# Zero rows up to 64 in the row-maxima products of an attention stage

**Profile.** How to read it: one execution, slowest core, us unless ns; L and a number is a source line. 1 busy time by engine, 2 the same in 40 slices (tenths; PEclk the granted TensorE clock), 3 DMA queues, 4 the chain that set the end, 5 groups by cost and what they waited for, 6 DMA issues and landing times.

```text
span 857.7 us, 18856 instructions
## 1 busy us (share of the span) xinstructions
PE 624.4 (73%) x6219; PEld 364.9 (43%) x6220; DVE 477.1 (56%) x1709; ACT 307.1 (36%) x555; POOL 339.3 (40%) x348
## 2 busy tenths in 40 slices
PE   2377279887046898989998999998999415988710
PEld 2243067665012444534444444444545214766600
DVE  6855157666243646445564545556675443866618
ACT  4111067654012343433434334342434214766500
POOL 2777647777410202010010101020075772777750
PEclk9999999999555999888989889896989756999955
DMA  9211533332151605024150504123011153333227
GB/s 267 68 54 53 102 80 110 98 101 75 55 198 48 222 2 206 17 83 140 50 173 2 198 26 137 61 86 112 2 48 41 47 97 71 115 100 103 83 88 246
DMA packets 83352, 82.82 MB, mean 97 GB/s; under 512 B 10374, under 2 KB 74332, under 8 KB 83164
## 3 DMA queue, kind: packets, MB, share of 16 engines
q1 hardware_dynamic: 68508, 55.69, 21.7%
q0 software_dynamic: 10368, 23.15, 8.1%
q10 hardware_dynamic: 4416, 3.16, 1.5%
HBM read 41.92 MB, written 39.99 MB: 96 GB/s over the span
## 4 chain that ended last, share of the span: by engine, by line
PE 45%; POOL 19%; issue 17%; DVE 11%; DMA 5%; ACT 2%; SPq 1%; DVEq 0%; POOLq 0%; ACTq 0%
POOL results_by_token L582 11%; POOL rows_by_expert L549 7%; PE banks L1286 5%; PE banks L1227 5%; PE banks L1236 4%; PE banks L1262 2%; PE banks L1509 2%; PE banks L1413 2%; PE banks L1240 2%; PE banks L1186 2%; DVE x_resident L1127 2%; PE banks L1199 2%; PE banks L1211 2%; PE banks L1264 2%; PE banks L1155 2%
## 5 line engine op out<-in xcount | busy, mean ns | idle before, releaser
L582 POOL DMA_INDIRECT results_by_token<-ysb,goes_to x160 | 159.0, 994 | 73.2 <-issue 47.0
L616 ACT ACTIVATE pT<-banks 128x1536 f32<-128x1536 f32 x64 | 92.8, 1449 | 102.7 <-PE banks L1264 102.7
L799 DVE TENSOR_REDUCE mraw<-banks 128x4 f32<-128x512 f32 x64 | 44.2, 690 | 97.7 <-PE banks L1211 89.5
L720 ACT ACTIVATE pT<-w_experts 128x384 f32 x160 | 74.9, 515 | 54.0 <-DMA tab<-tabc 42.0
L1509 PE MATMUL banks<-xT,pT 128*64 128x128 f32 x1280 | 90.4, 285 | 4.1 <-issue 0.2
L549 POOL DMA_INDIRECT rows_by_expert<-by_token,posi x80 | 77.2, 965 | 28.6 <-issue 23.3
L517 POOL CAST q_parts<-sig 128x512 bf16<-128x512 f32 x7 | 4.2, 606 | 194.5 <-DVE sig L790 194.5
L800 DVE TENSOR_REDUCE mraw<-banks 128x4 f32<-128x1024 f32 x64 | 77.7, 1214 | 0.0
L1509 PEld LDWEIGHTS banks<-xT,pT 128*64 128x64 f32 x1280 | 71.1, 140 | 14.6 <-issue 11.5
L1236 PE MATMUL banks<-q_stack,k_stack 64*128 64x256 bf16 x256 | 76.2, 298 | 0.0
L1489 PE MATMUL banks<-konst_sb,xt 128*128 128x128 f32 x160 | 36.5, 312 | 39.8 <-DMA xt<-rows_by_expert 39.8
(11 more groups left out here) (188 smaller groups left out, 1225.7 us busy)
## 6 DMA issues: line engine op xcount, KB each, us to landing
xt<-rows_by_expert SPq DMA_DIRECT2D x160, 64.5 KB
q_stack<-q_by_part SPq DMA_DIRECT2D x8, 1024.0 KB, 6.5
k_stack<-k_by_part SPq DMA_DIRECT2D x8, 1024.0 KB, 5.5
q_by_part<-q_parts SPq DMA_DIRECT2D x16, 384.0 KB, 3.1
k_by_part<-k_parts SPq DMA_DIRECT2D x16, 384.0 KB, 3.1
yg<-results_by_token POOLq DMA_DIRECT2D x8, 512.0 KB, 4.6
results_by_token<-ysb,goes_to POOLq DMA_INDIRECT x160
x_resident<-in_x SPq DMA_DIRECT2D x8, 256.0 KB, 5.2
```

Source lines behind the costliest of these rows:

```text
L582: pool.indirect_dma_start(out=results_dram, out_offset=bass.IndirectOffsetOnAxis(ap=goes_to[:, 2 * k + i:2 * k + i + 1], axis=0), in_=ysb[ ...
L616: nc.scalar.activation(pT[:, s % 2, :], banks[:, 3:6, :].rearrange("p a q -> p (a q)"), ACT.Exp, scale=SCALE).then_inc(a_exp, 1)
L720: last = nc.scalar.activation(w_tile[:, 2 * k + i, :], w_all[:, bass.ds(experts[key][k % 2 * 2 + i], EW)], ACT.Identity)
```

**Starting point.**

- median of 3 runs: 858.5 us (856.21 to 859.42)
- the profiled execution: 859.37 us, its span 857.7 us
- attention, by the transposes of the maxima: 266 to 674 us of the span
- PE busy: 624.4 us, 73% of the span
- DVE busy: 477.1 us, 56%
- ACT busy: 307.1 us, 36%
- POOL busy: 339.3 us, 40%
- granted TensorE clock, mean: 0.865 of 2.4 GHz

**Computes.**

```python
x = x + 0.5 * ffn(_layernorm(x))
x = x + attn(_layernorm(x))
x = x + 0.5 * ffn(_layernorm(x))

# attn: 16 heads of size 8, causal
qkv = x @ W_attn + b_attn
att = jnp.einsum('bhqd,bhkd->bhqk', q, k) * scale
att = jnp.where(causal[None, None, :, :], att, -jnp.inf)
att = jax.nn.softmax(att, axis=-1)
y = jnp.einsum('bhqk,bhkd->bhqd', att, v)
return y @ W_proj + b_proj

# ffn: 16 experts, each of the 4096 tokens goes to its best 2 of them
logits = xt @ Wg.T + bg
top_vals, top_idx = jax.lax.top_k(logits, 2)
```

**Modification.**

`select`, `mparts` and `mT` get room for 64 rows per half. `mparts` is now a view on the first 8 of 64 columns of `mparts_wide`, which VectorE sets to zero once in the setup; the constants behind `select` have zeros in rows 8 to 63 of each half already. `max_T` multiplies all 64 columns, so the transposes fill 64 rows per half, 56 of them zeros; ScalarE copies 128 partitions and not 72. `less_first` and `less_last` contract over 64 rows. The order and the number of instructions on all engines are the same but for the one memset on VectorE.

```diff
-MAXROWS = HALF + MAXP * GRP
...
-        select = sb("select", [MAXROWS, GRP, P], BF16)
+        select = sb("select", [P, GRP, P], BF16)
...
-        mparts = sb("mparts", [P, QT, MAXP, GRP], BF16)
-        mT = sb("mT", [MAXROWS, 2, QT * P], BF16)
+        mparts_wide = sb("mparts", [P, QT, HALF], BF16)
+        mparts = mparts_wide[:, :, 0:MAXP * GRP].rearrange("p t (a g) -> p t a g", a=MAXP)
+        mT = sb("mT", [P, 2, QT * P], BF16)
...
-                nc.scalar.activation(mT[:, s % 2, :], bank[7][0:MAXROWS, 0:QT * P], ACT.Identity, scale=-1.0).then_inc(a_mT, 1)
+                nc.scalar.activation(mT[:, s % 2, :], bank[7][:, 0:QT * P], ACT.Identity, scale=-1.0).then_inc(a_mT, 1)
...
-                nc.vector.tensor_copy(select[:, :, :].rearrange("p a k -> p (a k)"), kc[0:MAXROWS, K_SEL:K_SEL + GRP * P]).then_inc(s_asetup, 1)
+                nc.vector.tensor_copy(select[:, :, :].rearrange("p a k -> p (a k)"), kc[:, K_SEL:K_SEL + GRP * P]).then_inc(s_asetup, 1)
+                ch.mark(nc.vector.memset(mparts_wide[:, :, :], 0.0))
...
-                        last = nc.tensor.matmul(bank[7][r:r + MAXP * GRP, qt * P:(qt + 1) * P], mparts[:, qt, :, :].rearrange("p a g -> p (a g)"),
+                        last = nc.tensor.matmul(bank[7][r:r + HALF, qt * P:(qt + 1) * P], mparts_wide[:, qt, :],
...
                     r = slot_of(s, g) % 2 * HALF
-                    return slice(r, r + MAXP * GRP)
+                    return slice(r, r + HALF)
```

**Predicted.** TensorE's stream was taken to bound the attention, GpSimd the part after its first scatter. Gains of 44.2 us up to that scatter and 5.1 us after, 49.3 in total, from 859.37 gave 810.1 us; range 801 to 830.

**Outcome.** New time over old: 0.938, so faster.

Time after: 806.4 us median (802.34 to 807.68, 8 runs), before 859.4 us median (856.21 to 860.83, 8 runs). Ratio 0.938, 95% interval 0.936 to 0.940. The forecast was 810, its range 801 to 830. The profiled execution has a span of 804.4 us, against 857.7. Executions that ran in a slower state, at a lower granted clock, are left out of every ratio: one of 875.1 us of the kernel before, and one of 966.5 us of the kernel before with its addition moved.

What follows compares the result with a forecast made beforehand.

Steps and rivals of the forecast that it cites:

- The mechanism: TensorE's `weights` block: seven changes between 8 and 64 rows each cost a full wait; the change removes all seven.
- The block: TensorE's `weights` block, first start to mask: from 1.76 to 0.81 us, saving 0.95 us at 2.4 GHz.
- Loads in line: Rival, chance 0.06: each 64-row product waits for its own weights when its half is busy; block 1.56 us, time 849.
- half pace: Rival, chance 0.17: padded products run like `scores` twice, or VectorE lacks slack; block saving 0.62 us, time 828.
- The transposes: `max_T` on TensorE: 64 columns of weights and not 8 cost 0.03 us each, 47 times, 1.4 us lost.
- Hidden blocks: `weights` blocks before the first scatter whose saving vanishes in TensorE's waits; 47.4 of 56 count, six hide behind `add_attention`.
- the two blocks of the forecast: Blocks 49 and 50 save nothing: after unit 50 TensorE waits 3.85 us for a VectorE and GpSimd chain.
- the 0.6 of a block: Units 53 to 55: VectorE does router work between, its slack runs out, so 0.6 of a block's saving is lost.
- 45.0 + 2.3: Gain up to the first scatter: 47.4 blocks at 0.95 us, plus 2.3 us for about 8 blocks at 1.2 GHz.
- The clock: Up to the first scatter: the clock falls after six longer waits, 0.25 us each, 1.5 us lost; bounds 0 and 6.
- behind the first scatter: GpSimd sets the pace there; eight more blocks help only within its waits of 5.87 and 1.63 us: 5.1 us gained.
- The slack behind `divide`: Plain units after the change: VectorE ends at 4.65 us, leaving 0.35 us of slack, so nothing new waits.

Runs made afterwards that it cites:

- the grouped order: Kernel before, 8 rows, only the order inside the `weights` block changed: three changes of row count and not seven; 835.9 us, ratio 0.969.
- the runs with the addition moved: `add_attention` put ahead of combine and statistics in VectorE's order: in the changed kernel 786.0 us, ratio 0.912; in the kernel before 850.5 us, ratio 0.988.

**Why the prediction was right, and where not.**

**The mechanism** was right: at each of the seven changes in a block the next product waits for the one in front to end. The runs with 32 and 40 rows and the grouped order took it apart. The prediction named only the row count; what counts is the class of it.

**The block.** 0.81 us forecast, 0.79 measured; at 1.2 GHz 1.47 forecast, 1.39 measured. "Loads in line" is out: by it the block would be 1.56 us. The loads have a mean of 0.10 us each, eight to a half, and they are hidden behind products of the same half. This rival follows from the rule in the Trainium skill (TensorE: Matmul & The Clock Gate, The mechanism) that a weight load overlaps running products only where the row group differs. Here the measurement decides against that rule as it stands; the same section lets a load into a background weight buffer go ahead too, and no run here shows which buffer these loads used. The "half pace" is out too.

**The transposes**: 0.03 us each, as taken.

**Hidden blocks.** The six waits for L820 grew from 11.5 to 17.2 us, 5.7 = 6 x 0.95, as forecast, and the runs with the addition moved show that VectorE's order makes them. The wait behind unit 50 grew by 0.95 us, and just before block 50 there is a new one of 1.02 us for the row maxima; together they are the two blocks of the forecast. In units 53 to 55 more was lost than the 0.6 of a block: new waits of 0.56 and 0.72 us. Together with the blocks at 1.2 GHz the blocks' net gain is 56.3 - 5.7 - 1.7 - 1.6 = 47.3 us, the forecast 45.0 + 2.3.

**The clock, mis-sized and of the wrong sign.** The forecast took off 1.5 us to the first scatter, "0.25 us for each of six" longer waits. Measured: the other products ran about 6 us shorter. 0.90 of the clock was granted in that stretch and 0.89 before, but the stretch is 52 us shorter, so less work stood in the parts at 1.2 GHz. This and not the blocks is the gap between 44.2 us forecast and 52.1 measured. The move of the addition bears out that shorter waits go with a higher clock (0.91 to 0.96 in a turn): in the changed kernel the block behind each of the six waits of 2.8 to 3.1 us takes 1.07 to 1.40 us and not 0.79, and behind the six waits of 1.57 us after the move three do. No run changed the waits alone, so that they set the clock is argued and not shown.

**The step that failed: behind the first scatter.** The forecast had "the first four blocks bring the third group's positions 3.5 us nearer, all inside the 5.87; the next four close the 1.63", 5.1 us. Measured 1.1. The 1.63 us closed; the 5.87 became 6.00, since VectorE got a new wait, for a row buffer that the first group's scatters still read. I had followed GpSimd's waits for VectorE, but not VectorE's for GpSimd. With five buffers the stretch gives 6.2 us.

So the totals, 49.3 us forecast and 53.0 measured, agree as well as they do partly by luck: one term was 8 us too small and another 4 us too large.

**What did not come**: a new wait in the plain units. The slack behind `divide`, forecast as 0.35 us, was larger: in the unit after the one above VectorE, done with `divide`, idles for 0.85 us until TensorE has the next scores (453.48).

**What to carry to other kernels.**

Here products of 8 or 32 rows between products of 64 cost the stream some 0.14 us at each change at 2.4 GHz, in either half of the array: order such products by class, or pad them with zeros into the neighbours' class, which cost nothing in the products themselves. To see it in a trace, read the starts: a single product that takes as long as three of them marks a change. When an engine at the pace gets faster, look for each ring of buffers behind it and ask in both directions who waits for whom, and put what another engine waits for (here the addition that frees a bank) ahead of long work that nobody waits for yet.

**What the runs showed of the hardware that I had not expected.**

The class limit lies between 32 and 40 rows: 24 zero rows more change nothing, 32 more change everything. Weight loads of 64 rows are hidden even behind products in the same half of the array. And where six waits of about 3 us in a stream of 300 us gave way to six of 1.6 us, TensorE's busy time with the same products fell by 13.6 us, more than the 8.5 us of waiting that went, at a higher granted clock (0.96 and not 0.91 in a turn).
